# A graph network's third layer: the edge attributes' product with the keys' first weights moved to two early stages

## What was changed

The keys' part of the attributes' product (`EK = 1`: keys only) is computed in float32 by a new class `EdgeProducts`: tiles 0 to 47 in `scatter_records`, after the first layer's products, and tiles 48 to 78 in `load_sorted`. ScalarE copies each product to one of three buffers, and SyncE stores it to DRAM. `l2_edges` loads the stored product (256 KB a tile) beside the attributes, drops the keys' three products, and VectorE adds keys and values in two instructions. To make room, some buffers share memory.

```diff
+EK = 1
+EFIRST = 48
+class EdgeProducts:
+    OUT = 3
+    def turn(self, pe, t):
+        e = self.e
+        if t >= 2:
+            pe.wait_ge(self.copied, t - 1)
+        pe.transpose(e.ps[4 + t % 2][:, 0:P], e.eaAll[:, t % EFIRST, :], e.ident[:, :]).then_inc(self.turned, 1)
+    def tensor(self, pe, first, last):
+        e = self.e
+        pe.wait_ge(e.eaAll_in, 16 if last < ET else 16 * 3)
+        pe.wait_ge(e.eaW1_in, 16 * EK)
+        self.turn(pe, first)
+        for t in range(first, last):
+            if t + 1 < last:
+                self.turn(pe, t + 1)
+            pe.wait_ge(self.copied, t + 1)
+            for k in range(EK):
+                g = EK * t + k
+                if g >= 2:
+                    pe.wait_ge(self.taken, g - 1)
+                pe.matmul(e.ps[6 + g % 2][:, :], e.eaT[:, t % 2, :], e.eaW1[:, k * D:(k + 1) * D], start=True,
+                          stop=True).then_inc(self.summed, 1)
+    def scalar(self, a, first, last):
...
+        copy(first)
+        for t in range(first, last):
+            if t + 1 < last:
+                copy(t + 1)
+            for k in range(EK):
+                g = EK * t + k
+                a.wait_ge(self.summed, g + 1)
+                if k == 0 and t >= self.OUT:
+                    a.wait_ge(self.stored[t % self.OUT], 16 * (t // self.OUT))
+                a.activation(e.ewout[:, t % self.OUT, k * D:(k + 1) * D], e.ps[6 + g % 2][:, :],
+                             ACT.Copy).then_inc(self.taken, 1)
+    def sync(self, sp, first, last):
+        e = self.e
+        for t in range(first, last):
+            sp.wait_ge(self.taken, EK * (t + 1))
+            sp.dma_start(e.eaw[t * P:(t + 1) * P, :], e.ewout[:, t % self.OUT, :]).then_inc(self.stored[t % self.OUT], 16)
+        if last < ET:
+            sp.wait_ge(self.turned, last)
+            for tile, src in e.attribute_rest:
+                sp.dma_start(tile, src).then_inc(e.eaAll_in, 16)
+        for k in range(self.OUT):
+            sp.wait_ge(self.stored[k], 16 * len(range(k, last, self.OUT)))
...
@@ scatter_records: tensor, scalar, sync
             nodes.tensor(pe)
+            pe.wait_ge(nodes.taken, 3 * NB)
+            products.tensor(pe, 0, EFIRST)
             nodes.scalar(a)
+            products.scalar(a, 0, EFIRST)
             nodes.sync(sp)
+            products.sync(sp, 0, EFIRST)
@@ load_sorted: at the end of scalar (before its last wait), of sync (behind the spread loads), of tensor
+            products.scalar(a, EFIRST, ET)
                 sp.dma_start(e.spread[:, c % 2, :], ...).then_inc(back[c % 2], 16)
+            products.sync(sp, EFIRST, ET)
             i.then_inc(across, 1)
+            products.tensor(pe, EFIRST, ET)
@@ l2_edges
         @block.sync
         def _(sp):
+            def products(t):
+                if t >= U:
+                    sp.wait_ge(added, t + 1 - U)
+                sp.dma_start(e.ew[:, t % U, :], e.eaw[t * P:(t + 1) * P, :]).then_inc(wgot[t % U], 16)
...
                 sp.dma_start(e.ea[0:n, t % U, :], e.attributes[t * P:t * P + n, :]).then_inc(egot[t % U], 16)
+                if t >= 2:
+                    products(t - 2)
+            products(ET - 2)
+            products(ET - 1)
...
-                for ps, wh, wl in ((e.ps[1], e.kW1h, e.kW1l), (e.ps[2], e.vW1h, e.vW1l)):
-                    pe.matmul(ps[:, :], e.eaTh[:, t.u, :], wh[:, :], start=True, stop=False)
-                    pe.matmul(ps[:, :], e.eaTh[:, t.u, :], wl[:, :], start=False, stop=False)
-                    i = pe.matmul(ps[:, :], e.eaTl[:, t.u, :], wh[:, :], start=False, stop=True)
-                i.then_inc(m1, 1)
+                pe.matmul(e.ps[2][:, :], e.eaTh[:, t.u, :], e.vW1h[:, :], start=True, stop=False)
+                pe.matmul(e.ps[2][:, :], e.eaTh[:, t.u, :], e.vW1l[:, :], start=False, stop=False)
+                pe.matmul(e.ps[2][:, :], e.eaTl[:, t.u, :], e.vW1h[:, :], start=False, stop=True).then_inc(m1, 1)
...
-                v.tensor_tensor(hid, M1, e.gkv[:, t.u, :], ALU.add).then_inc(added, 1)
+                v.tensor_tensor(hid[:, 0:D], e.ew[:, t.u, :], e.gkv[:, t.u, 0:D], ALU.add).then_inc(st, 1)
+                v.tensor_tensor(hid[:, D:2 * D], e.ps[2][:, :], e.gkv[:, t.u, D:2 * D], ALU.add).then_inc(added, 1)
...
@@ program: behind the first layer's weights, SyncE loads 48 tiles of attributes (3 MB) and the keys' 128x512 weights
+            attribute_loads = [(e.eaAll_in, e.eaAll[:, :, :], given[0:EFIRST * P, :].rearrange("(t p) f -> p t f", p=P))]
...
@@ split_weights of the third layer: nine weights instead of ten
```

More of the change, by code:

```diff
@@ L459, in sync, with __init__, copy @@
             sp.wait_ge(self.stored[k], 16 * len(range(k, 2 * NB, self.SLOTS)))
-def scatter_records(e, nodes):
+class EdgeProducts:
+    OUT = 3
+    def __init__(self, e):
+        self.e = e
+        self.turned, self.copied, self.summed, self.taken = (
+            e.sem(f"ew_{f}") for f in ("turned", "copied", "summed", "taken"))
+        self.stored = [e.sem(f"ew_stored{k}") for k in range(self.OUT)]
+    def turn(self, pe, t):
[20 more added lines that the diff above has]
+        e = self.e
+        def copy(t):
+            a.wait_ge(self.turned, t + 1)
+            if t >= 2:
+                a.wait_ge(self.summed, EK * (t - 1))
+            a.activation(e.eaT[:, t % 2, :], e.ps[4 + t % 2][:, 0:P], ACT.Copy).then_inc(self.copied, 1)
+        copy(first)
[10 more added lines that the diff above has]
+    def sync(self, sp, first, last):
+        e = self.e
+        for t in range(first, last):
[7 more added lines that the diff above has]
+            sp.wait_ge(self.stored[k], 16 * len(range(k, last, self.OUT)))
@@ L465, in scatter_records @@
+def scatter_records(e, nodes, products):
     nc = e.nc
@@ L498, in turn @@
                         hold(v, (rank, it * (2 * SC) + SC))
-                    v.scalar_tensor_tensor(out=e.junk[:, j % (SC // 2), :], in0=e.nodeno[0:EP, :],
+                    v.scalar_tensor_tensor(out=e.junk[0:EP, j % (SC // 2), :], in0=e.nodeno[0:EP, :],
                                            scalar=e.dstf[:, bass.ds(c, 1)], in1=e.base[0:EP, :], op0=ALU.is_equal,
@@ L528, in _, with load_sorted @@
             g.wait_ge(kept, EC // SC)
-def load_sorted(e):
+def load_sorted(e, products):
     nc = e.nc
@@ L1417, in l2_edges @@
     egot = e.landed()
+    wgot = [e.sem(f"{name}_wgot{u}") for u in range(U)]
     vst, lst = e.landed(), e.landed()
@@ L1421, in l2_edges @@
                                        "relu", "high", "low", "m2k", "m2v", "vout", "logits"))
-    M1 = e.psum[:, 512:1536]
-    LN = 5
+    LN = 6
     PR = 3
@@ L1569, in statistics @@
                 at = t.n * LN
-                hold(v, (m1, t.n + 1), (got[0][t.u], t.turn * 16 + 16), (tx, 2 * t.n - 2))
+                hold(v, (m1, t.n + 1), (wgot[t.u], t.turn * 16 + 16), (got[0][t.u], t.turn * 16 + 16), (tx, 2 * t.n - 2))
                 hid = e.hid[:, t.r, :]
-                v.tensor_tensor(hid, M1, e.gkv[:, t.u, :], ALU.add).then_inc(added, 1)
-                hold(v, (added, t.n + 1))
+                v.tensor_tensor(hid[:, 0:D], e.ew[:, t.u, :], e.gkv[:, t.u, 0:D], ALU.add).then_inc(st, 1)
+                v.tensor_tensor(hid[:, D:2 * D], e.ps[2][:, :], e.gkv[:, t.u, D:2 * D], ALU.add).then_inc(added, 1)
+                hold(v, (st, at + 1), (added, t.n + 1))
                 for k in range(2):
                     v.bn_stats(e.st2[:, t.r, k, :], hid[:, k * D:(k + 1) * D]).then_inc(st, 1)
-                hold(v, (st, at + 2))
+                hold(v, (st, at + 3))
                 for k in range(2):
                     v.bn_aggr(e.mv2[:, t.r, k, :], e.st2[:, t.r, k, :]).then_inc(st, 1)
-                hold(v, (st, at + 4))
+                hold(v, (st, at + 5))
                 v.tensor_scalar(e.va2[:, t.r, :], e.mv2[:, t.r, :, 1], EPS, None, ALU.add).then_inc(vare, 1)
@@ L1585, in scales @@
                 v.reciprocal(e.rs2[:, t.r, :], e.sd2[:, t.r, :]).then_inc(st, 1)
-                hold(v, (st, t.n * LN + 5))
+                hold(v, (st, t.n * LN + 6))
                 v.scalar_tensor_tensor(out=e.nb2[:, t.r, :], in0=e.mv2[:, t.r, :, 0], scalar=-1.0, in1=e.rs2[:, t.r, :],
@@ L1757, in program @@
         e.vd = table("vd", SLOTS + P, D)
+        e.eaw = table("eaw", ET * P, EK * D)
         e.lgd = table("lgd", SLOTS + P, 16)
@@ L1787, in program @@
         e.dloc = sb("dloc", [P, NT])
-        e.ohT = sb("ohT", [P, SLOTS], BF16)
+        e.ohTf = sb("ohT", [P, SLOTS // 2])
+        e.ohT = e.ohTf[:, :].bitcast(BF16)
         e.laneP = sb("laneP", [P, 1])
@@ L1793, in program @@
         e.pen = sb("pen", [P, 2, SEG])
-        e.penF = sb("penF", [P, 16, SEG])
-        e.penB = sb("penB", [P, 16, SEG])
+        e.pens = sb("pens", [P, 2 * 16 * SEG])
+        e.penF, e.penB = (e.pens[:, k * 16 * SEG:(k + 1) * 16 * SEG].rearrange("p (h j) -> p h j", h=16) for k in range(2))
         e.wrow = sb("wrow", [16, 2 * P])
@@ L1830, in program @@
```

(42 more changed lines are left out.)

## What the kernel has to compute

```python
def _mlp(x, W1, b1, g, be, W2, b2):
    hdn = x @ W1 + b1
    hdn = _ln(hdn) * g + be
    hdn = jax.nn.relu(hdn)
    return hdn @ W2 + b2
kv_in = jnp.concatenate([h[src], edge_feat], axis=-1)   # edge_feat: 10000 x 128
k = _mlp(kv_in, hk_W1, ...)    # hk_W1: 640 x 512, its last 128 rows meet edge_feat
v = _mlp(kv_in, hv_W1, ...)
q = _mlp(h, hq_W1, ...)
logits = sum(q[dst] * k) / sqrt(32)
# softmax over the edges of each destination, weighted sum of v, a node network
```

## Where the time went without the edit

| what | us |
|---|---|
| median of three runs | 2558.46 (2556.69 to 2561.3) |
| the profiled execution, its own time | 2560.84 |
| its span in the trace | 2559.1 |
| first and last start of the keys' first product in `l2_edges` (79 of them) | 1322.2 and 1942.4 |
| from one step of `l2_edges` to the next, mean (620.2 / 78) | 7.95 |
| last store of the first layer's values in `scatter_records` issued | 184.3 |
| last record scatter of GpSimd starts | 260.3 |
| TensorE busy, share of the span | 76% |
| VectorE, ScalarE, GpSimd busy | 54%, 31%, 36% |
| granted TensorE clock, mean | 0.868 |

### One profiled run, no edit

How to read it: one execution, slowest core, us unless ns; L and a number is a source line. 1 busy time by engine, 2 the same in 40 slices (tenths; PEclk the granted TensorE clock), 3 DMA queues, 4 the chain that set the end, 5 groups by cost and what they waited for, 6 DMA issues and landing times. The chain is left out here.

```text
span 2559.1 us, 35898 instructions
## 1 busy us (share of the span) xinstructions
PE 1938.4 (76%) x7586; PEld 1153.6 (45%) x7599; DVE 1392.4 (54%) x3308; ACT 793.2 (31%) x1894; POOL 925.0 (36%) x939
## 2 busy tenths in 40 slices
PE   5580069689499699994849999999997598545593
PEld 2230023245254344443428888888885354323251
DVE  5765467556200365881247777777775473221465
ACT  0210024300211100551137777777775000201000
POOL 0188055075000274640014444444442000057470
PEclk9795589889699899997979999999999799755797
DMA  1110456265490274753044444444441560110471
GB/s 52 56 44 7 100 174 181 55 192 163 160 351 1 92 224 135 207 148 132 0 146 130 141 142 142 141 141 141 142 138 66 198 224 1 33 25 7 125 205 52
DMA packets 158746, 308.14 MB, mean 120 GB/s; under 512 B 52201, under 2 KB 70136, under 8 KB 158037
## 3 DMA queue, kind: packets, MB, share of 16 engines
q0 software_dynamic: 65392, 195.72, 25.9%
q1 hardware_dynamic: 89836, 107.81, 13.1%
q10 hardware_dynamic: 3449, 3.81, 0.5%
HBM read 245.58 MB, written 61.60 MB: 120 GB/s over the span
## 5 line engine op out<-in xcount | busy, mean ns | idle before, releaser
L740 POOL DMA_INDIRECT gb<-d_ts,srcI x168 | 161.4, 961 | 347.4 <-ACTq L1220 253.1
L1035 PE MATMUL psum<-gb,oh 128*128 128x512 f32 x504 | 281.5, 649 | 0.0
L1552 ACT ACTIVATE units<-psum,bkvc,gkvc 128x128 f32<-128x128 f32 x632 | 229.5, 473 | 1.0 <-PE psum L1510 0.8
L740 POOL DMA_INDIRECT sg<-d_tes,srcI x84 | 79.5, 946 | 318.0 <-POOLq L222 292.7
L1012 DVE TENSOR_TENSOR gb<-gb,wt 128x512 f32<-128x512 f32 x252 | 172.5, 685 | 0.2 <-issue 0.2
L1457 POOL DMA_INDIRECT d_lgd<-lg,oslot x79 | 79.6, 1008 | 257.0 <-DVE lg L1608 252.4
L1324 PE MATMUL psum<-msgs,marks 128*128 128x512 f32 x336 | 169.1, 628 | 3.5 <-DVE msgs L1285 2.5
L1010 DVE TENSOR_SCALAR oh<-lane,dloc 128x128 f32<-128x128 f32 x252 | 73.9, 293 | 154.2 <-PE psum L1035 99.8
L1453 POOL DMA_INDIRECT gkv<-d_tkv,osrc x79 | 76.9, 973 | 217.7 <-POOLq L1395 185.9
L1032 PEld LDWEIGHTS psum<-wt,oh 128*128 128x128 f32 x504 | 93.4, 195 | 115.7 <-issue 114.7
L1241 ACT ACTIVATE msgs<-t,srt 128x128 f32<-128x128 f32 x252 | 78.2, 388 | 202.5 <-DVE t L1269 191.7
(11 more groups left out here) (324 smaller groups left out, 4300.8 us busy)
## 6 DMA issues: line engine op xcount, KB each, us to landing
d_vd<-zeros SPq DMA_DIRECT2D x7, 3072.0 KB, 24.2
gb<-d_vd SPq DMA_DIRECT2D x21, 1024.0 KB, 5.5
W<-in_L_gnn_W SPq DMA_DIRECT2D x2, 4096.0 KB, 19.5
spread<-d_dlocd SPq DMA_DIRECT2D x6, 896.0 KB, 6.0
h3r<-d_h3d SPq DMA_DIRECT2D x84, 64.0 KB, 3.4
ea<-in_edge_attr SPq DMA_DIRECT2D x78, 64.0 KB, 1.8
Wqkv<-in_L_gnn_Wqkv SPq DMA_DIRECT2D x1, 3072.0 KB
d_h3d<-h SPq DMA_DIRECT2D x21, 128.0 KB, 2.3
```

The costliest lines, as they stand in the source:

```text
L740: g.indirect_dma_start(buf[:, t % ring, :], None, table[:, :], bass.IndirectOffsetOnAxis(ap=index[:, t:t + 1], axis=0)).then_inc(got[t % r ...
L1035: pe.matmul(e.acc[:, bass.ds(blk * D, D)], e.oh[:, u, :], e.gb2[:, u, :], start=False, stop=True, skip_group_check=True).then_inc(used, 1)
L1552: i = a.activation(e.units[:, (4 * k + c) * P:(4 * k + c + 1) * P], e.ps[3 + k][:, c * P:(c + 1) * P], ACT.Relu, scale=e.gkvc[:, 4 * k + c ...
```

## A guess before measuring

It took TensorE to pace the third layer's edge stage; 2558.5 - 49 (edge stage) + 28 (sorting stage) = 2537.5 us, with 1 us from splitting one weight fewer offset by early contention; forecast 2538 us, 2520 to 2556 us 8 times in 10.

## Measured

Change in run time: +0.91%.

| | before | changed |
|---|---|---|
| median, us | 2559.0 (2556.69 to 2561.3, four runs) | 2580.88 (2580.11 to 2587.58, four runs) |
| ratio to before | | 1.0091, 95% interval 1.0072 to 1.0111 |
| the profiled execution, its own time | 2560.84 | 2587.58 |
| its span | 2559.1 | 2585.5 |

The change makes the kernel 22 us slower; 21 us faster was forecast. The profiled execution of the changed kernel lies 6.7 us above its median, so shifts read from its trace come out a few microseconds larger than those of the medians.

What follows compares the result with a forecast made beforehand.

Steps and rivals of the forecast that it cites:

- Three products of 0.68 us leave each of 79 steps: Third layer's edge stage: dropping the keys' three TensorE products saves 54 us at most, 0.62 us a step, 49 us in all.
- the room behind TensorE: Edge stage: VectorE waits 0.77 us for ScalarE, ScalarE 1.24 us for TensorE; all three settle near 7.3 us a step.
- VectorE's add in two costs 0.15 us more: Edge stage: VectorE's one wide add becomes two, put at 0.15 us more in a step.
- The 48 products beside the record scatter: Records stage: 48 tiles run while GpSimd scatters and TensorE and ScalarE are idle, costing a few microseconds at most.
- 31 products come after the last spread load: Sorting stage: SyncE stores only after its last spread load, at 317.8 us; the stage ends near 354 us, 28 us later.
- forecast pace of 1.1 us a tile: Sorting stage: 0.60 us copy, 2.1 us store landing and three buffers give about 1.1 us a tile, 31 tiles about 34 us.
- Slower at 2567 us: Strongest opposite case: late tiles take 1.6 us, tail 44 us, edge step 7.5 us, 35 us back; slower overall given 0.08.
- 54 us bound: Edge stage: the most that removing the keys' three products, 0.68 us from each of 79 steps, could save.

## Review

### Why the prediction was wrong

The prediction forecast 2538 us, 21 us faster; the kernel took 2580.9 us, 22 us slower. **The main cause of the measured outcome is that products moved to an early stage were not free there: 31 of the 79 lengthened the sorting stage. With these 31 left out the kernel took 2549.8 us, 31.1 us less.** The second cause is one load's issue that held the start of the records stage: with two loads in the other order the kernel took 2569.5 us, 11.4 us less. Against both, the edge stage gave back 25 us.

The forecast missed by 43 us. In the profiled executions 24 us of that is time that the edge stage did not give back, 15.8 us is the issue that the forecast had no term for, and 7.5 us is a longer end of the sorting stage. (These add to 47 us, as the profiled executions lie some 5 us further apart than the medians.) The largest error is thus in the edge stage, though the largest loss is not.

- **"Three products of 0.68 us leave each of 79 steps, 54 us at most, and 49 us of it come back."** The bound was right and the return was mis-sized: the stage's 78 steps took 621.8 us before and 596.9 us after, 24.9 us less, and the step fell from 7.97 to 7.65 us and not to 7.3 us. **The failed step is the room behind TensorE.** The forecast let VectorE, ScalarE and TensorE all come to rest near 7.3 us, and counted a wait of 0.77 us of VectorE for ScalarE's root as slack. It is a round trip: VectorE writes the variance, ScalarE takes the root, VectorE goes on. With TensorE's wait for VectorE shortened the wait for the root was still 0.40 us a step (26.3 us in 66 times), so that of the mean 0.86 us before (53.3 us in 62) only 0.46 us was room. With 0.04 us for the second add, these rows give an estimate of 7.97 - 0.46 + 0.04 = 7.55 us for the step, where 7.65 us was measured. The changed kernel's trace also showed TensorE waiting for VectorE's last add of the previous tile; with that wait shortened the kernel took 2574.8 us, 6.1 us less, and the step was 7.60 us. In that run VectorE waited for no other engine but for the 0.40 us, as far as the profile names one. Three steps of four took about 7.5 us, and the fourth, in which VectorE paused 0.65 us before its add, about 8.0 us. Taking 0.20 us off VectorE's chain as well brought the step to 7.51 us. So by these traces VectorE's chain of dependent instructions sets the step, and not TensorE with its 7.3 us; the cause of the pause, and why only half of the 0.20 us came back, are open.
- **"VectorE's add in two costs 0.15 us more."** Too much: from the add's start to the next instruction's start are 1.33 us before (1603.69 to 1605.02 us) and 1.37 us after (1630.05 to 1631.42 us).
- **"The 48 products beside the record scatter cost a few microseconds at most."** Right for the products: from the first to the last scatter are 145.7 us before and 146.5 us after. Their input's load was not priced. Behind 3 MB of attributes in 512-byte rows the issue of the next 256 KB held SyncE for 15.55 us, the block could not end, and the records stage began 15.8 us later. With the small load ahead of the large one its issue took 0.36 us. This term is missing from the forecast sum, and by the 11.4 us of that run it alone takes half of the forecast gain.
- **"31 products come after the last spread load, 28 us of them exposed."** The mechanism was right and its size was too small: the stage grew by 35.5 us in the profiled run. The forecast pace of 1.1 us a tile was near (0.97 us undisturbed, 1.21 us on average with the waits), but the first store, behind an 896 KB load, took 6.5 us to land and not 2.1 us, so that the fourth product's copy began at 340.85 us, when VectorE's last mask of the stage was all but done. With the stores issued by ScalarE the kernel took 2570.3 us, only 10.6 us less: its 31 tiles then took 50 us, in a stage that had 35 us left for them. Of the 35.2 us that the late products cost in the sorting stage, that placement saved 14.6 us and 20.6 us stayed, at a slower pace a tile; whether another placement would hide them was not tried.
- **"Slower at 2567 us, if the late products run slowly and VectorE holds the step at 7.5 us."** This named the right two places. The edge stage was worse than it said (a step of 7.65 us, 25 us back and not 35 us) and the end of the sorting stage better (35.5 us and not 44 us, 1.21 us a tile and not 1.6; TensorE's granted clock was 0.50, the 1.2 GHz level, from 341 to 345 us, but 1.00, the 2.4 GHz level, from 350 to 365 us). With 25 us back and 35 us lost the sum is 10 us slower, and the unforeseen issue makes up most of the rest.

With the two loads turned, the stores on ScalarE and the shorter wait together the kernel took 2548.2 us (ratio 0.9965, 0.9950 to 0.9980): the idea gains 0.35% once its side costs are eased, much less than its 54 us bound.

### What to carry to other kernels

Before counting an engine's idle time as room, ask whether it waits for work that it ordered itself: such a round trip stays when the rest gets shorter. Work moved to an idle stretch needs a place in each queue that it passes, loads and stores included; here TensorE and ScalarE were free, but SyncE's one slow issue, the late place of its stores and the pace of copy and store set the cost. Where a block ends when its loads have been issued, put the large one with many small rows last: here that took 11.4 us off.

### What the runs showed of the hardware

- A DMA's issue can hold the issuing engine while the loads ahead of it are moving: 15.55 us for 256 KB behind 6 MB, 0.36 us for the same load ahead of the 3 MB in 512-byte rows. The long issue ended at 107.5 us and the 3 MB ahead of it landed at 111.3 us, so it did not last until all of that had moved.
- Stores moved from SyncE to ScalarE are not free for ScalarE: each issue took 0.33 us, and with the wait for its own copy a tile took 1.3 us where it had been 0.97 us. The Trainium skill, page "DMA: Bandwidth & Descriptors", section "Issuing engines are not separate DMA queues", says that starting DMAs on several engines saves only the sequencers' time, as all end on the same 16 DMA engines. The traces agree in so far as the stores landed in 2.0 us (median) from either queue; the 14.6 us that the move took off the tail came from the stores' earlier place in the order.
- In the changed kernel's edge stage GpSimd's scatter of the logits took 1337 ns on average in place of 1008 ns, and its gather of the queries 1221 ns in place of 970 ns, while its scatter of the values (986 and 989 ns) and its gather of keys and values (974 and 977 ns) stayed as they were. More DMA traffic alone (181 GB/s for 142) does not explain that, as it meets all four. The scatter of the logits now runs beside VectorE's new add, whose operands both lie in SBUF (1622.53 us beside 1622.46 to 1623.15 us); the two that stayed almost never run beside an instruction of VectorE that reads two SBUF operands. The cause was not tried, and nothing that sets the end was seen to wait for it.
